# The incoming state as (keys^T rows) Wv, in a kernel of a layer between two int8 FFNs

**Profiler page.** How to read it: one execution, slowest core, us unless ns; L and a number is a source line. 1 busy time by engine, 2 the same in 40 slices (tenths; PEclk the granted TensorE clock), 3 DMA queues, 4 the chain that set the end, 5 groups by cost and what they waited for, 6 DMA issues and landing times.

```text
span 1128.7 us, 22160 instructions; the slowest of 8 cores (1122.1 to 1128.7 us)
## 1 busy us (share of the span) xinstructions
PE 1076.7 (95%) x8572; PEld 696.4 (62%) x8572; DVE 660.4 (59%) x1082; ACT 326.3 (29%) x576; POOL 187.6 (17%) x318
## 2 busy tenths in 40 slices
PE   4798989999999999999999999999999999999997
PEld 3345465678578568668667767757858744444443
DVE  6866766554645555555555465474442366666667
ACT  3841313123423423432432442441441410000000
POOL 0587888830000000000000000000000000000000
PEclk9999999999999999999999999999999999999999
DMA  8505334321211312212312212220126113444442
GB/s 264 173 26 164 95 121 135 122 74 58 57 57 57 58 38 76 58 38 76 57 39 76 50 46 76 35 61 38 17 80 232 53 63 113 137 142 137 132 113 93
DMA packets 89335, 99.80 MB, mean 88 GB/s; under 512 B 66192, under 2 KB 66192, under 8 KB 89232
## 3 DMA queue, kind: packets, MB, share of 16 engines
q1 hardware_dynamic: 67824, 78.46, 23.3%
q0 software_dynamic: 4224, 14.68, 4.1%
q10 hardware_dynamic: 17184, 5.25, 2.5%
HBM read 53.81 MB, written 29.36 MB: 74 GB/s over the span
## 4 chain that ended last, share of the span: by engine, by line
PE 86%; DVE 4%; DMA 3%; DVEq 2%; issue 2%; ACT 1%; POOLq 1%; POOL 0%; ACTq 0%; SPq 0%
PE PS L370 19%; PE PS L436 17%; PE PS L452 15%; PE PS L571 14%; PE PS L345 6%; PE PS L592 4%; DMA UTH<-BC 2%; PE PS L420 2%; PE PS L501 2%; PE PS L520 1%; POOLq L1361 1%; PE PS L541 1%; PE PS L552 1%; PE PS L465 1%; DMA WG<-wf 1%
## 5 line engine op out<-in xcount | busy, mean ns | idle before, releaser
L571 PE MATMUL PS<-WV,WQ 128*128 128x512 bf16 x768 | 168.2, 379 | 0.0
L370 PE MATMUL PS<-WV,UTH 128*128 128x512 bf16 x672 | 153.5, 379 | 6.8 <-DMA UTH<-BC 6.8
L571 PEld LDWEIGHTS PS<-WV,WQ 128*128 128x128 bf16 x768 | 74.9, 98 | 90.8 <-issue 0.7
L452 PE MATMUL PS<-UTH,WG 128*128 128x256 bf16 x1024 | 129.1, 273 | 0.0
L1438 POOL TENSOR_SCALAR HBD<-HS,PAR 128x256 f32<-128x256 f32 x32 | 18.3, 585 | 630.5 <-PE PS L528 512.6
L370 PEld LDWEIGHTS PS<-WV,UTH 128*128 128x128 bf16 x672 | 62.9, 98 | 85.5 <-issue 15.3
L452 PEld LDWEIGHTS PS<-UTH,WG 128*128 128x128 bf16 x1024 | 97.5, 98 | 18.7 <-issue 5.9
L436 PE MATMUL PS<-UTH,WK 128*128 128x256 bf16 x704 | 88.3, 274 | 4.4 <-DVE R L818 4.4
L370 PE MATMUL PS<-WV,UTL 128*128 128x512 bf16 x336 | 79.4, 379 | 0.0
L436 PEld LDWEIGHTS PS<-UTH,WK 128*128 128x128 bf16 x704 | 69.1, 98 | 16.7 <-issue 5.3
L345 PE MATMUL PS<-WF,UQT 128*128 128x512 bf16 x320 | 74.2, 385 | 4.4 <-DVE KT L893 3.9
(11 more groups left out here) (203 smaller groups left out, 1647.9 us busy)
## 6 DMA issues: line engine op xcount, KB each, us to landing
XS<-x SPq DMA_DIRECT2D x20, 512.0 KB, 4.0
x2s<-XS SPq DMA_DIRECT2D x16, 512.0 KB, 2.9
os<-OFS SPq DMA_DIRECT2D x16, 512.0 KB, 2.6
WQ<-os SPq DMA_DIRECT2D x16, 512.0 KB, 5.1
WK<-x2s SPq DMA_DIRECT2D x16, 512.0 KB, 3.4
y<-WK SPq DMA_DIRECT2D x15, 512.0 KB, 2.6
WG<-wf SPq DMA_DIRECT2D x8, 512.0 KB, 14.5
WQ<-wv SPq DMA_DIRECT2D x4, 512.0 KB, 18.2
```

Of the source, the lines that this page charges most:

```text
L370: ins = e.matmul(ps, x[:, dt * 256 + il * 128:dt * 256 + (il + 1) * 128], WV[:, c:c + 512], start=(n == 0), stop=(n == 23))
L452: ins = e.matmul(ps[:, m * 256:(m + 1) * 256], WG[:, c:c + 128], x[:, dt * 256:(dt + 1) * 256], start=(n == 0), stop=(n == 23))
L571: ins = e.matmul(ps, OT[t % 4][:, b:b + 128], WV[:, c:c + 512], start=(n == 0), stop=(n == 23))
```

**Timings so far.**

| what | value |
|---|---|
| median of 3 runs | 1131.75 us (1131.07 to 1194.49) |
| the profiled execution's own time | 1130.3 us |
| its span, slowest core (all: 1122.1 to 1128.7) | 1128.7 us |
| PE (TensorE) busy | 1076.7 us, 95% |
| DVE (VectorE) busy | 660.4 us, 59% |
| ACT (ScalarE) busy | 326.3 us, 29% |
| POOL (GpSimd) busy | 187.6 us, 17% |
| chain that ended last | PE 86%, DVE 4%, DMA 3% |
| DMA of 512 KB of x, median from issue to landing | 4.0 us |

**Computes.**

```python
x = x + 0.5 * ffn(layernorm(x), rhs)          # int8 by row and column scales, 1024 -> 1024
x = x + attn(layernorm(x))
x = x + 0.5 * ffn(layernorm(x), rhs)

def attn(u):                                  # 16 heads, dk 32, dv 64
    q, k, v, g = u @ Wq, u @ Wk, u @ Wv, u @ Wg
    gk = log_sigmoid(u @ Wgk1 @ Wgk2 + bgk2) / 16
    # per head and row: h = h * exp(gk) + k^T v ; o = (q * scale) h
    o = o * rsqrt(mean(o * o) + eps) * gnw * (g * sigmoid(g))
    return o @ Wo
```

**Modification.** The short rounds no longer compute v. With u the rows and k~ the keys times their decay, k~^T v = (k~^T u) Wv. Each short round adds u^T k~ (1024 x 512) to a sum, by `pe_p`; ScalarE copies the first round's product and VectorE adds the others. Once, in the first main round, `pe_state` multiplies the sum by Wv; of that product, which spans pairs of heads, the blocks on the diagonal are read. u is now kept as rows in bf16 parts and turned by DMA in the short rounds too, not by TensorE. In each short round both units of k stand ahead of the FFN of the next rows. The statistics of the rows after those are taken at the end of a round. GpSimd splits all of Wk, Wq, Wv and Wg alone, with no work of ScalarE. Wo is loaded in float32 in the last main round, scaled and rounded by ScalarE, and its low part is made by GpSimd.

```diff
+    def pe_p(e, r):
+
+        for il in range(2):
+            e.wait_ge(*at("a_khn", r, il))
+            e.wait_ge(*at("v_kl", r, il))
         for dt in range(8):
+            ps = unit(e, "p", r, dt)
+            for il in range(2):
+                u, k = UN[r % 2][il], KN[il]
+                for n, (ul, kl) in enumerate(((0, 0), (1, 0), (0, 1))):
+                    ins = e.matmul(ps, u[ul][:, dt * 128:(dt + 1) * 128], k[kl],
+                                   start=(il + n == 0), stop=(il == 1 and n == 2))
+            done(ins, "t_p", r, dt)
...
+    def pe_state(e):
+
+
+        e.wait_ge(*at("v_pl", 7))
+        e.wait_ge(*at("g_wv", 7))
+        for mc in range(4):
+            ps = bank(6 + mc // 2)[:, (mc % 2) * 256:(mc % 2 + 1) * 256]
+            n = 0
+            for plo, wlo in ((0, 0), (1, 0), (0, 1)):
+                for dt in range(8):
+                    c = wlo * 8 * D + dt * D + mc * 256
+                    ins = e.matmul(ps, PTB[dt][:, plo * 512 + mc * 128:plo * 512 + (mc + 1) * 128], WV[:, c:c + 256],
+                                   start=(n == 0), stop=(n == 23))
+                    n += 1
+        done(ins, "t_s", NP - 1, 1)
...
     def tensor_body(e):
         pe_setup(e)
         pe_busy(e, 24)
-        pe_u(e, 0, 0)
         for r in range(NP):
-            if r == 0:
-                pe_v_first(e)
-                pe_z(e, r)
-                pe_v(e, r, 1, 0)
-                pe_gk(e, r)
-                pe_v(e, r, 1, 1, between=((12, lambda: pe_uq(e, r + 1, 0)),))
-                pe_uq(e, r + 1, 1)
-                pe_f1(e, r + 1, 0)
-                pe_qk(e, "k", WK, r, 0)
-                pe_f1(e, r + 1, 1)
-            else:
-                pe_v(e, r, 0, 0)
-                pe_z(e, r)
-                pe_v(e, r, 0, 1)
-                pe_gk(e, r)
-                pe_v(e, r, 1, 0, between=((16, lambda: pe_uq(e, r + 1, 0)),))
-                pe_uq(e, r + 1, 1)
-                pe_f1(e, r + 1, 0)
-                pe_v(e, r, 1, 1)
-                pe_f1(e, r + 1, 1)
-                pe_qk(e, "k", WK, r, 0)
-            pe_u(e, r + 1, 0)
-            pe_qk(e, "k", WK, r, 1)
-            pe_u(e, r + 1, 1)
+            turns = ((0, lambda: pe_uq(e, r + 1, 0)), (1, lambda: pe_uq(e, r + 1, 1)))
+            pe_z(e, r)
+            pe_gk(e, r)
+            pe_qk(e, "k", WK, r, 0)
+            pe_qk(e, "k", WK, r, 1, between=turns)
+            pe_f1(e, r + 1, 0)
+            pe_f1(e, r + 1, 1)
             for il in range(2):
                 pe_tk(e, r, il)
-            for il in range(2):
-                pe_s(e, r, il)
+            pe_p(e, r)
...
+            if r == NP:
+                pe_state(e)
...
+    def dve_p(e, r, dt):
+
+        e.wait_ge(*at("t_p", r, dt))
+        last = r == NP - 1
+        e.wait_ge(*at("a_p0", dt))
+        if r > 1:
+            e.drain()
+        dst = EP[:, dt % 2 * 512:(dt % 2 + 1) * 512] if last else PT[dt]
+        done(e.tensor_tensor(dst, PT[dt], bank(unit_bank["p", r, dt]), ALU.add), "v_p", r, dt)
+
+    def dve_pl(e, dt):
+        e.wait_ge(*at("a_ph", dt))
+        done(e.tensor_tensor(PTB[dt][:, 512:1024], EP[:, dt % 2 * 512:(dt % 2 + 1) * 512], PTB[dt][:, 0:512],
+                             ALU.subtract), "v_pl", dt)
+
+    def dve_kl(e, r, il):
+        e.wait_ge(*at("a_khn", r, il))
+        if r > 0:
+            e.wait_ge(*at("t_p", r - 1, 7))
+        done(e.tensor_tensor(KN[il][1], bank(tk_bank(r, il)), KN[il][0], ALU.subtract), "v_kl", r, il)
...
+        for il in range(2):
+            dve_mean(e, 1, il)
+        for il in range(2):
+            dve_largest(e, 1, il)
+        row_scales(e, 1)
+        for il in range(2):
+            dve_scaled(e, 1, il)
         for r in range(NP):
-            dve_stats(e, r + 1)
-            dve_scales(e, r + 1)
-            dve_magic(e, r + 1, 0)
-            dve_magic(e, r + 1, 1)
             dve_min(e, r)
-            dve_f1(e, r + 1, 0)
             dve_scan(e, r)
-            dve_x2(e, r + 1, 0)
+            dve_apply(e, r + 1, 0)
+            dve_kt(e, r, 0)
+            dve_f1(e, r + 1, 1)
             dve_u(e, r + 1, 0)
-            if r == 0:
-                dve_kt(e, r, 0)
-            dve_apply(e, r + 1, 1)
+            dve_x2(e, r + 1, 1)
+            dve_kt(e, r, 1)
+            dve_ul(e, r + 1, 0)
             dve_u(e, r + 1, 1)
-            if r > 0:
-                dve_kt(e, r, 0)
-            dve_kt(e, r, 1)
             for il in range(2):
-                dve_ul(e, r + 1, il)
-        dve_h(e, NP - 1, 1)
+                dve_kl(e, r, il)
+            dve_ul(e, r + 1, 1)
+            if r == NP - 1:
+                dve_p(e, r, 0)
+                for dt in range(1, 8):
+                    dve_p(e, r, dt)
+                    dve_pl(e, dt - 1)
+                dve_pl(e, 7)
+                break
+            sums = iter(range(8 if r > 0 else 0))
+
+            def add(k):
+                for dt in itertools.islice(sums, k):
+                    dve_p(e, r, dt)
+
+            dve_mean(e, r + 2, 0)
+            add(2)
+            dve_mean(e, r + 2, 1)
+            add(2)
+            dve_largest(e, r + 2, 0)
+            add(1)
+            dve_largest(e, r + 2, 1)
+            add(1)
+            row_scales(e, r + 2)
+            add(1)
+            dve_scaled(e, r + 2, 0)
+            add(1)
+            dve_scaled(e, r + 2, 1)
...
+    def act_wo(e, c):
+
+        s = WOS[c % 4]
+        e.wait_ge(d_wo[c % 4], 16 * (c // 4 + 1))
+        done(e.activation(s, s, AF.Identity, scale=GNP[:, 0:1]), "a_wos", c)
+        e.wait_ge(*at("a_wos", c))
+        done(e.copy(WV[:, c * D:(c + 1) * D], s), "a_wo", c)
...
+            else:
+                for c in range(4):
+                    act_wo(e, c)
...
             act_sg(e, r, 1)
+            if not more:
+                act_wo(e, 4)
+                act_wo(e, 5)
             act_g(e, r, 2)
             act_sg(e, r, 2)
+            if not more:
+                act_wo(e, 6)
+                act_wo(e, 7)
             act_sq(e, r, 0)
             act_rs(e, r, 0)
...
+            if r == NR - 1:
+                for c in range(8):
+                    e.wait_ge(*at("a_wo", c))
+                    for p in pieces(D):
+                        ins = e.tensor_tensor(WV[:, (8 + c) * D:(9 + c) * D][:, p], WOS[c % 4][:, p],
+                                              WV[:, c * D:(c + 1) * D][:, p], ALU.subtract)
+                    done(ins, "g_wo", c)
...
-        e.wait_ge(d_gwo, 32 * 8)
+        e.wait_ge(*at("t_q", NR - 1, 1))
         for c in range(8):
-            e.dma_start(WV[:, c * D:(c + 1) * D], woh_d[c * 128:(c + 1) * 128, :]).then_inc(d_wo, 16)
-            e.dma_start(WV[:, (8 + c) * D:(9 + c) * D], wol_d[c * 128:(c + 1) * 128, :]).then_inc(d_wo, 16)
+            if c >= 4:
+                e.wait_ge(*at("g_wo", c - 4))
+            e.dma_start(WOS[c % 4], wo_d[c * 128:(c + 1) * 128, :]).then_inc(d_wo[c % 4], 16)
         e.wait_ge(*at("t_k", NR - 1, 1))
         for t in range(4):
+            b_load_x(e, t)
+        for t in range(4):
+            e.wait_ge(*at("g_wo", 4 + t))
             b_load_o(e, t)
```

More of the change, by code:

```diff
@@ L117, in build_program @@
     WFS = WG[:, :].bitcast(F32)
-    STG = [AM[:, 0:D], AM[:, D:2 * D], GS[:, 0:D], GS[:, D:2 * D]]
-    WVS = STG + [WQ[:, c * 2 * D:(c + 1) * 2 * D].bitcast(F32) for c in range(4)]
-    WKS = [STG[c // 2][:, (c % 2) * KD:(c % 2 + 1) * KD] for c in range(8)]
+    WKS = [WQ[:, c * 2 * KD:(c + 1) * 2 * KD].bitcast(F32) for c in range(8)]
+    WQS = [(AM, GS)[c // 4][:, (c % 4) * KD:(c % 4 + 1) * KD] for c in range(8)]
+    WVS = [WG[:, c * 2 * D:(c + 1) * 2 * D].bitcast(F32) for c in range(8)]
+    STG = [QT[:, 0:512], QT[:, 512:1024], KHN[:, :]]
+    UN = [[[OFS[:, 0:D], GT[:, :].bitcast(BF16)], [OFS[:, D:2 * D], HBD[:, :].bitcast(BF16)]],
+          [[VS[:, (2 * il + lo) * 512:(2 * il + lo + 1) * 512].bitcast(BF16) for lo in range(2)] for il in range(2)]]
+    KN = [[R0[:, (2 * il + lo) * 256:(2 * il + lo + 1) * 256].bitcast(BF16) for lo in range(2)] for il in range(2)]
+    PT = [(AM, GS)[dt // 4][:, (dt % 4) * 512:(dt % 4 + 1) * 512] for dt in range(8)]
+    PTB = [p.bitcast(BF16) for p in PT]
     DG, DGS = QT, VS
@@ L125, in build_program @@
     X2 = [WK[:, i * 2 * D:(i + 1) * 2 * D].bitcast(F32) for i in range(4)]
+    WOS = [x.bitcast(F32) for x in OT]
     fronts = [(n, il) for n in range(NR) for il in range(2)]
@@ L138, in signal @@
         S[name] = Signal(sem(name), keys)
-    signal("v_t1", fronts[2:])
+    early = [(n, il) for n, il in fronts if n <= NP]
+    ahead = [(r, il) for r, il in fronts if r < NP]
+    parts = [(r, dt) for r in range(NP) for dt in range(8)]
+    signal("v_t1", [k for k in fronts if k not in early])
+    for nm in ("a_t1", "v_mean", "a_mid"):
+        signal(nm, early)
+    signal("v_sc", early[2:])
+    signal("v_kl", ahead)
+    signal("t_p", parts)
+    signal("v_p", parts[8:])
```

(192 more changed lines are left out.)

231 lines of the change are left out of this document (91 added, 140 removed).

**Predicted.** The prediction took TensorE to bound the short rounds before the change. It summed 1131.75 + 6 (main rounds 5 us sooner, less 11 for the state) + 16 in the last main round to about 1154, said 1155, range 1134 to 1168.

**After the run.** Slower: a run takes 3.4% more time than it did.

| | before | after |
|---|---|---|
| median | 1132.2 us | 1169.97 us |
| ratio to before, 95% interval | | 1.0337 [1.0317, 1.0358] |
| profiled execution | 1130.3 us | 1170.8 us |
| its span, slowest core | 1128.7 us | 1169.2 us |
| PE busy | 1076.7 us, 95% | 1060.8 us, 91% |

The change is slower by 3.4%, about 38 us, although TensorE has less to do.

What follows compares the result with a forecast made beforehand.

Steps and rivals of the forecast that it cites:

- TensorE's saved products would turn into waits in the short rounds: Short rounds: TensorE saves 33 us in three rounds but waits behind the last FFN matmul for about 15 us of VectorE steps.
- the product with Wv would cost 11 us: Start of the main rounds: multiplying the sum by Wv, worth 48 matmuls of 512 columns, gives back 11 us.
- the split of Wo would stop TensorE in the last main round: Last main round: Wo's low parts wait behind GpSimd's HBD step, so ScalarE's square comes late and 16 us are lost.
- 45 us a short round: Short rounds: each takes 45 us, 135 in all, against 46.7 a round before.
- 33 us of TensorE's matmuls: Short rounds: what TensorE itself would need a round after the change, before any waiting for VectorE.
- the main rounds would begin 5 us sooner: End of the short rounds: main rounds begin 5 us sooner, less 11 for the state, so 6 us later.
- 16 us in the last main round: Last main round: ScalarE takes the square only near 905, which TensorE needed at 888.9, so 16 us are lost.
- The other side: Short rounds: VectorE's chain hides, rounds near 36 us, main rounds 32 us sooner, about 1127; chances faster 0.06, within 2% 0.42.

**Why the prediction was right in direction and short in size.**

**Direction and mechanism: right.** It forecast 1155 us, slower, with 1134 to 1168 as range; the kernel took 1170. That TensorE's saved products would turn into waits in the short rounds, that the product with Wv would cost 11 us, and that the split of Wo would stop TensorE in the last main round, all came as said. Two terms of the sum were too small.

**Main cause of the measured outcome.** The change takes a net 33 us of matmuls out of TensorE's three short rounds (v less the sum over u^T k~, at 0.227 us for 512 columns), and none of them reaches the end, because two new orders make TensorE wait and one new product is added.
- Last main round, 22.5 us: Wo is loaded in float32 there, and GpSimd makes its low parts only behind an HBD step (a copy of the state) that waits for an output product; the next loads, ScalarE and with it the square of the output wait for that. With four low parts put ahead of that step alone the kernel took 1.0206 of before instead of 1.0337, 14.8 us less, and the last tile's mean squares came 16.8 us sooner. The other 5.6 us: TensorE still stops 3.3 us, in the trace behind ScalarE's passes over Wo between the gates, and the matmuls behind that stop run slower. No run without these passes was made.
- Short rounds, 7.0 us instead of a gain: with both units of k ahead of the FFN, TensorE has nothing to do while VectorE works on the FFN's result; it waited 21.9 us in three rounds for the weighted keys. With the second unit of k put back behind the FFN alone that wait was 6.8 us, the main rounds began 13.4 us sooner, and the kernel took 1.0233 of before, 11.8 us less.
- Product of the sum with Wv, 10.5 us in the trace: with both orders put back the kernel took 1.0072 of before, and with 92 of that product's 96 matmuls left out as well 0.9998.

**Step that failed first: 45 us a short round.** It was added up from 33 us of TensorE's matmuls and some 12 of waiting, so that the main rounds would begin 5 us sooner. They began 7.0 us later, 12 off the forecast: the first z, the first gate product of a round, came 1.5 us late, and a round took 48.5 us ((216.1 - 70.6) / 3). The wait was sized rightly: 11.0 us a round were measured. The term that was too small is the 33: TensorE was busy 37.5 us a round (112.6 in three), because its clock falls in such waits and the matmuls behind them had been priced by rows at the full level. The granted clock was 0.78 on the mean from 70 to 120 us, a part of it at the level of 1.2 GHz and not of 2.4 GHz; the 48 matmuls of the sum took 13.4 us in the third round at a granted clock of 0.80, while the 48 of the same size behind them took 10.45 at 1.00. With matmuls that nobody reads put into the waits, and a granted clock of 0.99 over the three rounds, the matmuls that are read took 33.0 us a round (123.3 us busy less 24.3 for the unread ones, by three), and a round 45.9 us ((208.95 - 71.19) / 3), near the forecast 45. The kernel's time fell by less, from 1.0337 to 1.0307 of before, with intervals that overlap; so the clock is the missing part of the forecast's round and not the main lever.

**Step that failed second: 16 us in the last main round.** It was 22.5. The forecast chain ran from the output product over the HBD step, the low parts of four chunks, the load of the last chunk and its two passes on ScalarE to the square, and held TensorE from 888.9 to 905 on the old time scale. The chain was of that kind but not of those links. It went through the low parts of only two chunks and the second of the four loads, and then along ScalarE's own program order, in which the gate stands between the chunks: the gate's copy, VectorE's clamp on it, three activations, and only then the passes of the last two chunks. From the end of the output product to the square 20 us had been forecast and 23.0 were measured (902.0 to 925.0). The clamp took 2.78 us there, while the others of that line took 0.43, which is 2.4 of these 3. The square's first half, 0.7 us up to the mean squares, was not in the sum either; the stop was 19.9 us. Behind it the mean squares, sixteen gate matmuls and the spreading product took 1.55, 3.53 and 1.20 us, in the kernel before 0.75, 1.85 and 0.69: another 3 us, most of it the lower clock (0.5 granted in that slice), and some 0.4 the mean squares' wait for the second half of the square.

**The other side: wrongly placed.** The forecast's way to a time that is not slower was to be VectorE's work hidden and rounds near 36 us (the old 46.7 less the net 10.9 saved, so with the old waits in them). With the order of k undone the rounds were still 44 us long ((202.75 - 70.7) / 3), and in three rounds 8.1 us of waits before the sums and 6.8 before the keys remained. What brings the time back to before's is the last main round and the order of k together, and then the product with Wv.

**What stays open.** Wo's passes were not tried at another place than the last main round. With both orders undone and the product left out the kernel has begun its main rounds' z at 209.7, 9.9 us sooner than before, and ends level with it; from there to the last tile's mean squares 7.8 us of the gain are lost (5.1 in the run with the product), and ScalarE's passes lie in that stretch, but no run without them was made. The rest of the change, u turned by DMA, the statistics at the end of a round and the splits by GpSimd alone, was not undone by itself, so what keeps the rounds at 44 us and not 36 is not shown.

**What to carry to other kernels.**

When products are taken from an engine, ask which waits they lay over: what counts is the time from the first result that another engine needs to the next product that needs its answer, and an order that puts all independent products ahead of it can cost more than was saved. Follow work that is moved to an idle engine back through that engine's own program order: an in-order engine that meets one late wait holds all that stands behind it, and here an engine that was idle 61 us caused the longest stop. Price matmuls behind a new wait by rows of the lower clock too, and let the range cover both.

**What was not expected of the hardware.**

- The turning of the first u by DMA was slow to be issued. Its two issues on SyncE took 5.60 and 5.09 us, where the next two took 1.23 and 2.09. Eight loads of Wv, 4 MB, had been issued on the same queue from 44.9 us on; that they held the turning up is likely but not shown (start us, us, engine, line, operation, tiles):

```profile
53.30 5.60 SPq L1544 DMA_TRANSPOSE UTH<-OFS  x1
59.01 5.09 SPq L1546 DMA_TRANSPOSE UTL<-GT  x1
64.20 0.53 SPq L1536 DMA_DIRECT2D XS<-x  x1
64.85 1.23 SPq L1544 DMA_TRANSPOSE UTH<-OFS  x1
66.18 2.09 SPq L1546 DMA_TRANSPOSE UTL<-HBD  x1
```

- VectorE's clamp of 128x512 float32 values, 0.43 us otherwise, took 2.78 us when GpSimd was in a run of subtractions. It waited out the whole run: GpSimd's 24 pieces ended at 918.16, the clamp at 918.44, and on each of the eight cores it took 2.78 to 4.10 us and ended 0.28 or 0.29 us behind the run, whenever it had begun. With the order of k undone seven cores show the same; on the eighth the clamp took 0.55 us in the middle of the run. The Trainium skill, page "SBUF — State Buffer", section "Who interferes with whom", has a rule that fits: VectorE in a two-port mode and GpSimd hold a shared port pair in turn, and whoever comes second is blocked for the whole instruction. The trace agrees in direction but not in length, since a GpSimd piece takes 0.67 us on average and the clamp lost 2.4 to 3.7 us.
- How long the lower clock stands behind a stop differs from core to core. Behind the stop of 19.9 us, the same on all eight cores within 0.02 us, the mean squares were slow on all (1.55 or 1.56 us), but the last eight of the sixteen gate matmuls took 1.91 us on three cores and 1.04, the full rate, on two. With Wo's low parts put ahead TensorE stopped for 3.3 us on every core; the mean squares behind it took 1.55 or 1.56 us on five cores and 1.11 on three, and on two cores everything behind the stop ran at the full rate. So a stop of 3.3 us can bring the lower clock, but does not always.
